# Own keys stored inside the second attention, bias and tree rows loaded at other points of the queue

## What was changed

- The stage that stored the own keys is gone; the same three stores are issued inside the second attention, after the load of the first context rows, and waited for by the queue before the own keys are loaded back.
- In the second attention the context rows of batch 1 are loaded ahead of the query stores, and the queries of batch 1 right behind them.
- In the third layer's experts the 12 `early` transfers are issued one or two per expert, ahead of that expert's weight loads. In the first layer's experts they stay behind all experts.
- The tree's first rows are loaded at the end of the fourth attention's queue program, into space shared with that attention's bias rows; `top_out` is loaded in the tree stage and waited for by TensorE before the first product that reads it.
- The fourth attention's staging buffers lie one half buffer set later, so GpSimd waits for the query stores before its second group instead of before the fourth block of its first.

```diff
-                def load_own(n):
+                def store_own():
+                    z = kept["z"]
+                    for j in range(2):
+                        sp.dma_start(own_rows1.rearrange("(t j) q d -> j q t d", j=2)[j],
+                                     z[j * S:(j + 1) * S, :, :]).then_inc(sg["own_stored"], DMA)
+                    sp.dma_start(own_cols1.rearrange("b p q -> p b q"),
+                                 zt.rearrange("p (b q) -> p b q", q=S)).then_inc(sg["own_stored"], DMA)
+
+                def load_rows(n):
...
                     sp.dma_start(rows_in[j][:, 0:SK // KT, :],
                                  ctx_rows[n].rearrange("(t p) d -> p t d", p=KT)).then_inc(sg[f"rows_loaded_{j}"], DMA)
+                    if n == 0:
+                        store_own()
+                        sp.wait_ge(sg["own_stored"], 3 * DMA)
                     sp.dma_start(rows_in[j][0:S, NT - 1, :], own_rows1[n]).then_inc(sg[f"own_loaded_{j}"], DMA)
                     sp.dma_start(own_cols[j][:], own_cols1[n]).then_inc(sg[f"own_loaded_{j}"], DMA)
-                    if n:
-                        load_q(n)
-
                 if own_keys:
...
-                    load_own(0)
+                    load_rows(0)
+                    load_rows(1)
                     sp.dma_start(select[:], d["negsel"][0:R, 0:R, :]).then_inc(sg["constants"], DMA)
                     store_all_q()
-                    for n in range(1, B):
-                        load_own(n)
+                    load_q(1)
+                    for n in range(2, B):
+                        load_rows(n)
+                        load_q(n)
                     return
...
+                into, of = kept["tree_early"]
+                sp.wait_ge(sg["biased"], GROUPS * R * NP)
+                sp.dma_start(into, of).then_inc(sg["tree_early"], DMA)
+                sp.wait_ge(sg["tree_early"], DMA)
...
-                                if g == 0 and r == R - 1 and j == 0:
+                                if g == 1 and r == 0 and j == 0:
                                     pool.wait_ge(sg["q_product"], 4 * UNITS)
                                     wait_stored(pool, UNITS)
...
                 def step(i, j, two_more, one_more):
+                    e = 2 * i + j
+                    if stats_of is None:
+                        for into, of in early[len(early) * e // E:len(early) * (e + 1) // E]:
+                            sp.dma_start(into, of).then_inc(sg["early_loaded"], DMA)
...
                 emit(sp, before, step)
-                for into, of in early:
-                    sp.dma_start(into, of).then_inc(sg["early_loaded"], DMA)
+                if stats_of is not None:
+                    for into, of in early:
+                        sp.dma_start(into, of).then_inc(sg["early_loaded"], DMA)
...
-        early = row[0:NODES, 0:TREE_P, 0:OUT]
-        rows_of = d_rows = c.dram["tree_rows"].rearrange("(p n) r -> n p r", p=TREE_P)
-        stage_norm(c, c.x, z, zt, early=((early, rows_of[0:NODES, :, 0:OUT]), (top_out[:], d_rows[0:NODES, :, OUT:ROW])))
+        stage_norm(c, c.x, z, zt)
...
+                sp.dma_start(top_out[:], d["tree_rows"].rearrange("(p n) r -> n p r", p=TREE_P)[0:NODES, :, OUT:ROW]).then_inc(
+                    sg["top_out"], DMA)
...
+                pe.wait_ge(sg["top_out"], DMA)
                 pe.wait_ge(sg["masked"], TOP)
...
-                    stage_own_keys(c, z, zt)
```

More of the change, by code:

```diff
@@ L34 @@
 TREE_P, FAN, DEPTH = 4, 4, 5
+TREE_TOP = 4
+TREE_NODES = (FAN ** TREE_TOP - 1) // 3
+TREE_OUT = FAN * D + FAN
+TREE_ROW = TREE_OUT + FAN * D
 G = (FAN ** (DEPTH + 1) - 1) // 3
@@ L353, in stage_row_attention @@
         else:
-            raw = sb("raw", [D, NT * D])
+            raw = kept["raw"]
         p_all = kept["p"] if side is not None else sb("p", [TP, P_SLOTS * NKP])
@@ L364, in stage_row_attention @@
         select = sb("select", [R, R, TP])
-        spread = sb("spread", [D, QW])
-        minus = sb("minus", [D, D])
-        scaled = [sb(f"scaled{b}", [D, QW]) for b in range(2)]
+        spread = kept["spread"] if side is not None else sb("spread", [D, QW])
+        minus = kept["minus"] if side is not None else sb("minus", [D, D])
+        scaled = kept["scaled"] if side is not None else [sb(f"scaled{b}", [D, QW]) for b in range(2)]
         m_fold = kept["m_or_u"][:, 0:H * D].rearrange("p (h d) -> p h d", d=D)
@@ L373, in stage_row_attention @@
             side_rows = side
-            mask_rows = sb("mask_rows", [TP, SK])
+            mask_rows = kept["mask_rows"]
         else:
@@ L1330, in _ @@
             sp.wait_ge(sg["stored"], DMA)
[L1333 to L1345, removed]
 def stage_qkv(c, layer, zt, q_t, k_t, v_ext, wo, wo_bias):
@@ L1803, in step @@
                         if stats_of is not None:
-                            e = i * 2 + j
                             sp.wait_ge(sg["stats"], e + 1)
@@ L2125, with tree_rows, layer3_ffn @@
         -0.82215223, 0.17087277]
-def layer3_ffn(c):
+def tree_rows(c, row):
+    of = c.dram["tree_rows"].rearrange("(p n) r -> n p r", p=TREE_P)
+    return row[0:TREE_NODES, 0:TREE_P, 0:TREE_OUT], of[0:TREE_NODES, :, 0:TREE_OUT]
+def layer3_ffn(c, row):
     with ExitStack() as st:
@@ L2136, in layer3_ffn @@
         W = PAIRS * TREE_P
[L2137 to L2140, removed]
+        ROW = TREE_ROW
+        IN, BIAS, OUT = 0, FAN * D, TREE_OUT
+        TOP, NODES = TREE_TOP, TREE_NODES
         PF = TREE_P * FAN
-        row = sb("row", [128, W, ROW])
         zt = row[:, W // 2 + 2, 0:TOK]
@@ L2457, in program @@
         c.ones = sb("ones", [128, 128])
-        c.ybias = sb("ybias", [TP, D])
         c.ps = st.enter_context(nc.psum_tensor("ps", [128, 8, 512], F32))
@@ L2477, in program @@
             kept = {"n": sb("n_a1", [D, H, D]), "m_or_u": sb("m_or_u_a1", [D, H * D]),
-                    "prologue": sb("prologue_a1", [D, TOK + 3 * B // 2 * 4 * S])}
+                    "prologue": sb("prologue_a1", [D, TOK + 3 * B // 2 * 4 * S]), "z": sb("z_a1", [TP, PAIRS, D])}
             with ExitStack() as inner:
@@ L2481, in program @@
                 w = sb("w_a1", [128, 2, H, D])
-                z = sb("z_a1", [TP, PAIRS, D])
+                z = kept["z"]
                 zt = kept["prologue"][:, 0:TOK]
@@ L2498, in program, with place @@
             sb = alloc(c, third)
-            side_rows = sb("side_rows", [TP, H // 2, SK])
-            p_all = sb("p_a3", [128, 2 * H // 4 * SK])
+            shared = sb("shared", [128, PAIRS * TREE_P * TREE_ROW])
+            at = 0
+            def place(partitions, size):
+                nonlocal at
+                at += size
+                return shared[0:partitions, at - size:at]
+            side_rows = place(TP, H // 2 * SK).rearrange("p (h s) -> p h s", s=SK)
+            p_all = place(128, 2 * H // 4 * SK // 2 + TOK + 3 * B // 2 * 4 * S)
             w = p_all[:, 0:2 * H * D].rearrange("p (k h d) -> p k h d", k=2, h=H)
             z = p_all[0:TP, 2 * H * D:2 * H * D + PAIRS * D].rearrange("p (t d) -> p t d", d=D)
-            kept = {"n": sb("n_a3", [D, H, D]), "m_or_u": sb("m_or_u_a3", [D, H * D]), "p": p_all, "side": side_rows,
-                    "prologue": p_all[:, 2 * H * D + PAIRS * D:]}
+            rows = shared[:].rearrange("p (w r) -> p w r", r=TREE_ROW)
+            kept = {"side": side_rows, "p": p_all, "prologue": p_all[:, 2 * H // 4 * SK // 2:],
+                    "n": place(D, H * D).rearrange("p (h d) -> p h d", d=D), "m_or_u": place(D, H * D),
+                    "raw": place(D, SK // KT * D), "mask_rows": place(TP, SK), "tree_early": tree_rows(c, rows),
+                    "spread": place(D, 4 * TP), "scaled": [place(D, 4 * TP) for _ in range(2)], "minus": place(D, D)}
             if LAST >= 6:
@@ L2511, in program @@
                 stage_row_attention(c, 1.0, False, kept)
-        if LAST >= 8:
-            layer3_ffn(c)
+            if LAST >= 8:
+                layer3_ffn(c, rows)
         stage_store(c)
```

## The program it belongs to

```
x = x + cross_attention_0(norm(x), ctx)
x = x + attention_and_experts_0(norm(x))           # 2 layers, 8 experts each
# second attention: keys are the 1500 context rows and the 56 own rows ("own keys")
x = x + attention_1(ctx, norm(x))                  # kv_input = concat([norm_m(ctx), norm_l(norm(x))])
x = x + ternary_ffn(norm(x))
x = x + attention_2(norm(x), ctx, ctx)
x = x + experts_2(norm(x))                         # 8 experts, capacity routing
# fourth attention: scores + attention_bias (16 heads x 56 x 1500) + mask
x = x + attention_3(norm(x), ctx, bias, mask)
x = x + tree_ffn(norm(x))                          # 4 trees, depth 5, fan 4: only visited nodes count
```

## Where the time went without the edit

| what | value |
|---|---|
| time, median of 3 runs (lowest to highest) | 3466.49 us (3457.34 to 3467.18) |
| the profiled execution's own time, and its span | 3474.73 us, 3472.7 us |
| granted TensorE clock, mean over the span | 0.878 |
| busy: PE, DVE, ACT, POOL | 83%, 64%, 50%, 33% |
| experts of the third layer: one expert | 13.0 us |
| DVE idle at a stage boundary where no transfer is waited for (start of the fourth attention) | 0.44 us |
| start of the second attention's first exponential | 1270.07 us |

### Its profile

The page is one execution under the profiler, slowest core; times in us unless marked ns, Lnnn a source line. Parts: engine busy times, 40 slices in busy tenths (PEclk is TensorE's granted clock), DMA queues, the critical chain, the costliest instruction groups (busy, mean ns, idle before and its releaser), DMA issues. The chain is left out here.

```text
span 3472.7 us, 51634 instructions
## 1 busy us (share of the span) xinstructions
PE 2883.3 (83%) x17169; PEld 2299.4 (66%) x17169; DVE 2239.3 (64%) x5961; ACT 1728.1 (50%) x3702; POOL 1134.1 (33%) x743
## 2 busy tenths in 40 slices
PE   4888888578697869999999974397999999997287
PEld 2445554366465649999999973175788888886186
DVE  4666665453353458888888863514888888885855
ACT  1444444132132248888788741031777777774037
POOL 1676667210020021111111000002666667663052
PEclk6999989678777889999999985597999999998668
DMA  4444431003102341110111000026211111210075
GB/s 107 109 97 112 107 83 31 6 2 88 38 0 68 80 136 31 31 31 16 31 31 31 7 7 13 12 59 186 71 57 53 55 62 54 62 49 18 0 188 158
DMA packets 151621, 206.56 MB, mean 59 GB/s; under 512 B 18043, under 2 KB 119332, under 8 KB 150860
## 3 DMA queue, kind: packets, MB, share of 16 engines
q1 hardware_dynamic: 143180, 173.92, 18.2%
q0 software_dynamic: 8192, 29.48, 3.3%
HBM read 144.93 MB, written 16.06 MB: 46 GB/s over the span
## 5 line engine op out<-in xcount | busy, mean ns | idle before, releaser
L720 POOL TENSOR_TENSOR sb_p_a<-sb_side_rows,sb_mask_rows 112x500 f32<-112x500 f32 x384 | 505.2, 1355 | 708.8 <-DMA sb_mask_rows<-mask 521.6
L753 DVE TENSOR_TENSOR sb_pt_lo<-ps,sb_pt_hi 125x448 fp32r<-125x448 f32 x800 | 495.8, 620 | 243.1 <-ACT sb_pt_hi L659 241.8
L659 ACT ACTIVATE sb_pt_hi<-ps 125x448 fp32r<-125x448 f32 x800 | 433.1, 541 | 281.3 <-PE ps L518 279.5
L506 PE MATMUL ps<-sb_ct_hi,sb_q_hi 128*112 128x500 f32 (+2 forms) x896 | 382.2, 427 | 22.2 <-DVE sb_part_max L767 15.5
L1218 POOL TENSOR_TENSOR sb_p_sum<-sb_p_sum,sb_p 125x896 f32<-125x896 f32 x160 | 335.1, 2094 | 73.2 <-ACT sb_p L1162 60.3
L1242 DVE TENSOR_REDUCE sb_part_max<-ps 112x1 f32<-112x500 f32 x384 | 244.9, 674 | 164.9 <-PE ps L1082 163.5
L507 PE MATMUL ps<-sb_ct_hi,sb_q_lo 128*112 128x500 f32 (+2 forms) x896 | 325.8, 364 | 0.0
L508 PE MATMUL ps<-sb_ct_lo,sb_q_hi 128*112 128x500 f32 (+2 forms) x896 | 325.7, 363 | 0.0
L700 POOL TENSOR_TENSOR sb_rows_in<-sb_rows_in,sb_gb 125x512 f32<-125x512 f32 x48 | 62.0, 1292 | 803.6 <-ACT sb_rows_in L650 803.6
L1162 ACT ACTIVATE sb_p<-ps 125x896 f32<-125x896 f32 x192 | 176.0, 917 | 247.0 <-PE ps L1057 242.0
L535 PE MATMUL ps<-sb_pt_hi,sb_cn_hi 125*128 125x448 f32 x800 | 296.9, 371 | 0.3 <-DVE sb_pt_lo L753 0.2
(11 more groups left out here) (333 smaller groups left out, 5722.4 us busy)
## 6 DMA issues: line engine op xcount, KB each, us to landing
sb_keys<-sb_k_high SPq DMA_DIRECT2D x128, 187.5 KB, 3.9
sb_q_lo<-qk SPq DMA_DIRECT2D x32, 448.0 KB, 3.2
sb_w<-f_w SPq DMA_DIRECT2D x48, 256.0 KB, 3.7
sb_ct<-ctxT SPq DMA_DIRECT2D x16, 750.0 KB
sb_keys<-sb_k_low SPq DMA_DIRECT2D x64, 187.5 KB, 4.0
sb_context<-ctx SPq DMA_DIRECT2D x16, 750.0 KB
sb_rows_in<-ctx SPq DMA_DIRECT2D x16, 750.0 KB
sb_raw<-ctxT SPq DMA_DIRECT2D x16, 750.0 KB, 4.2
```

Source lines behind the costliest of these rows:

```text
L506: pe.matmul(out, q_hi[j][:, rows], ct_hi[j][:, k0:k0 + kn], start=True, stop=False)
L659: act.activation(pt_hi[b][:], ps[0:KT, TURN_BANK + s % 2, 0:QW], ACT.Copy).then_inc(sg["pt_high"], 1)
L720: pool.tensor_tensor(p[slot_of(g, r)][:, k0:k1], side_rows[:, hp, k0:k1], mask_rows[:, k0:k1], ALU.add).then_inc(sg["biased"], 1)
L753: dve.tensor_tensor(pt_lo[b][:], ps[0:KT, TURN_BANK + s % 2, 0:QW], pt_hi[b][:].bitcast(F32), ALU.subtract).then_inc(sg["pt_low"], 1)
```

## Expected

Three places where the whole core stands still for a transfer were taken as the bound: 12.5 + 9.5 + 3 = 25 us, 22 kept, so 3466.5 - 22 = 3444.5 us, range 3433 to 3457.

## Timing with the edit

Run time went down by 0.54%.

| | before | after |
|---|---|---|
| median time (lowest to highest, 14 runs each) | 3466.15 us (3457.18 to 3479.8) | 3443.25 us (3437.57 to 3465.75) |
| ratio of after to before, 95% interval | | 0.9946 (0.9932 to 0.9960) |
| profiled execution: its time, its span | 3474.73 us, 3472.7 us | 3465.75 us, 3462.8 us |

The medians lie 22.9 us apart; by the ratio the change is worth 18.7 us, and by its interval 14 to 24 us. The profiled execution of after is the longest of its 14, so the two spans differ by 9.9 us only. A comparison has to go stage by stage, not by the span.

A forecast was written before the change was run, and what follows sets the result against it.

The forecast's parts named there:

- Experts, 12.5 us forecast: End of the last experts: issuing the twelve queued transfers one or two per expert gives about 12.5 us, experts losing nothing.
- Tree, 9.5 us forecast: Norm ahead of the tree: moving the two loads waited for at its end gives 9.5 us back.
- Second attention, 3 us forecast: Second attention: missing own-keys stage, later fold end and removed ScalarE wait net 8 - 13 + 8 = 3 us back.
- 8 us for the stage of the own keys that goes: Start of the second attention: the stage that stored the own keys goes, 8.47 less 0.44, 8 us back.
- 13 us lost in the fold: Second attention: first query store comes later, three staging buffers are full by about 13 us, fold ends some 13 us later.
- 8 us won because ScalarE no longer waits for the second context rows: Second attention: ScalarE's 11.09 us wait, which held the first exponentials, goes; about 8 us of it should show.
- The first store at 23 us: Second attention: first query store issued 9 + 5.2 + 5.9 + 3 = 23 us after the stage began.
- The allowance for the clock: Whole kernel: 22 of 25 us kept, since an early idle TensorE may restart at half clock after the longer store wait.
- The other side, 3470 us: Second attention: all issues behind row load stall, fold ends over 30 us later, about 3470 us; within 0.3% had chance 0.12.

## Review

### Why the prediction came out right, and what in it was off

The main cause of the measured gain is the removal of two times in which the whole core stood for transfers at a stage's end. Of the 22.6 us that the touched stages show between the profiled executions, 12.6 are at the end of the third layer's experts (223.1 to 210.5 us) and 9.6 at the norm ahead of the tree (18.1 to 8.5 us); the rest, 0.4 us, is the second attention.

- *Experts, 12.5 us forecast.* It was argued that bias rows and fold weights, issued one or two per expert, land while experts compute, and that the experts lose nothing by it. Both held. The stage gave 12.6 us, an expert still takes 13.0 us, and with these loads put back behind the experts VectorE idled 13.70 us at the stage's end and the kernel took 3461.39 us, against 3443.25 with the change.
- *Tree, 9.5 us forecast.* The norm ahead of it gave 9.6 us. With the two loads put back there VectorE idled 8.88 us and the kernel took 3451.87 us. Neither load was waited for by a computing engine at its new place.
- *Second attention, 3 us forecast, 0.4 measured.* Three terms made this: 8 us for the stage of the own keys that goes, 13 us lost in the fold (TensorE's products of the queries with folded weights, each copied by VectorE and stored) because the first query store comes later, and 8 us won because ScalarE no longer waits for the second context rows. The first and the third were right: idle time at the attention's start fell from 8.47 to 0.38 us, and between the fold's end and the first exponential 7.8 us less passed (16.0 to 8.2 us). The mis-sized term is the second: the fold ended 16.0 us later, counted from the stage's start (27.9 to 43.9 us), not 13. Of this, 14.07 us are a wait of TensorE for VectorE, which had its three staging buffers full and itself waited 16.49 us for the first store; the store was issued 14.2 us later than before (23.2 and 9.0 us after the stage's start). The other 1.9 us are slower matmuls: the fold's 64 took 27.31 us before and 29.25 us after, without the wait. 8 - 16 + 8 leaves nothing. With only the rows of the second batch put back behind the query stores the fold ended 9.0 us sooner and the first exponential came 1.4 us sooner than in the changed kernel, and the kernel took 3440.23 us. With the second attention wholly in its old form and the other parts kept, the kernel took 3444.46 us, 1.2 us from the changed one.
- *The first store at 23 us.* It was issued 23.2 us after the stage's start, and this agreement is in part luck. The forecast added 5.2 us of waiting, 5.9 us for one slow issue and 3 us to the 9 us of before. In those 9 us was a slow issue of 5.91 us, for the own keys of the first batch, which took 0.33 us now. In its place the stores of the own keys took 7.5 us to issue (6.89 and 0.60), the wait 5.5 us and the own keys of the second batch 5.88 us.
- *The allowance for the clock.* Of the sum of 25 us, 22 were kept, for a TensorE that restarts slowly behind the store wait. It did: behind the 14.07 us pause it was granted 0.54 of full speed for 6.1 us, nearly all of it at its lower level of 1.2 GHz. But before the change the fold began like this, with 0.52 for 6.3 us and as many matmuls, behind 9.54 us of idle time (columns: start:end, us, busy time and count of PE, PEld, DVE, ACT and POOL, granted clock, DMA share, GB/s; first before, then after):

```profile
1226.10:1232.40 6.30, 6.29 (x9) 3.03 (x10) 3.62 (x16) 0.00 (x0) 0.00 (x0) 0.52 0.24 67
```

```profile
1257.70:1263.80 6.10, 6.10 (x9) 2.97 (x10) 3.90 (x7) 0.00 (x0) 0.00 (x0) 0.54 0.99 329
```

  So only 1.9 us net are left of this cost: the slow start at the fold's beginning became shorter (0.50 up to 1231.0 us, 0.81 in the 4 us after that), and a second one came in its middle. That the total of 22 lies so close to the 22.9 us between the medians is in part luck: the allowance of 3 us covers a fold that was 3 us worse, 1.9 of it slower matmuls and 1.1 a longer wait. The ratio puts the gain at 18.7 us, with 14 to 24 as its interval, and 22 lies inside it.
- *The other side, 3470 us.* It needed a fold that ends over 30 us later, and got 16.0. The own stores did stall behind the first rows as feared there (6.89 us to issue two), but the own loads of the first batch did not, 0.33 us; by then the queue had waited for the stores.

### What to carry to other kernels

Where a stage ends only once its queue has finished its transfers, a large transfer issued late keeps all engines waiting. The time between the last engine's end and the next stage's start is read from the timeline, and here it could be taken at face value (12.96 and 9.97 us idle, 12.6 and 9.6 us won), since the transfers fitted beside what ran earlier. Inside a stage the same didn't hold. The rows of the second batch, loaded ahead of the query stores, took 9.0 us from the fold and gave ScalarE 7.6 us; only the first instruction that needed both, here the first exponential, showed the sum. When stages that no one touched wander by 17 us from execution to execution, compare the touched stages alone, over several executions where there are some: one touched boundary, too, was 2.5 us shorter in a single profile.

### What the runs showed of the hardware that was not expected

- The time to issue a transfer depends on what was issued ahead of it: 28 KB of own keys took 0.33 us to issue when the queue had just waited for its stores, and 5.88 us right behind a 750 KB load of context rows in 512 B pieces; two stores behind such a load took 6.89 us, where the same two took 0.83 us before the change. The Trainium skill's page "DMA: Bandwidth & Descriptors", section "Issuing engines are not separate DMA queues", calls the sequencer's time to initiate a DMA usually small relative to the DMA itself. Here it was not: the 5.88 us of issue stand against 1.9 us from issue to landing for other transfers of 28 KB in the same execution (`sb_queries`, 128 of them). Such issues make up over half of the 23.2 us ahead of the first query store in the changed kernel. What fills up there was not tried.
- The granted clock of TensorE behind the same short pause wasn't the same in each execution. After the experts TensorE had run at 1.00 for its last 11.8 us and then paused 2.52 us, in the changed kernel and also in the one with the tree's loads in its norm; the next matmuls ran at 0.85 in one, a mix of both levels, and at 0.50, the lower level of 1.2 GHz, in the other (windows: start:end, us, busy time and count of PE, PEld, DVE, ACT and POOL, granted clock, DMA share, GB/s; first after, then the other):

```profile
2366.40:2370.40 4.00, 3.99 (x32) 4.00 (x34) 3.62 (x22) 1.46 (x2) 0.00 (x0) 0.85 0.01 4
```

```profile
2354.50:2361.00 6.50, 6.49 (x32) 6.50 (x33) 4.80 (x26) 1.46 (x2) 0.00 (x0) 0.50 0.01 3
```

  The same 32 matmuls took 3.99 and 6.49 us: 2.5 us that a comparison of two single profiles would have credited to the change.
- The first attention, the same code in all six, took from 604.8 to 621.6 us. Its stretch from 450 us to its end was granted 0.89 in the shortest and 0.81 in the longest, with 1055 and 1089 recorded matmuls in it; its first 88 us 0.92 and 0.61 (windows of the shortest, then of the longest):

```profile
12.30:100.00 87.70, 44.81 (x109) 21.51 (x110) 38.23 (x56) 13.23 (x19) 16.26 (x4) 0.92 0.47 118
...
450.00:616.90 166.90, 136.31 (x1055) 79.34 (x1055) 93.39 (x147) 70.08 (x89) 122.94 (x59) 0.89 0.24 53
```

```profile
12.30:100.00 87.70, 45.72 (x98) 21.51 (x98) 36.76 (x54) 12.37 (x19) 15.16 (x3) 0.61 0.45 112
...
450.00:633.70 183.70, 154.61 (x1089) 89.40 (x1088) 98.90 (x153) 72.74 (x92) 127.30 (x61) 0.81 0.22 51
```

  The first 88 us don't decide it: the kernel before was granted 0.61 there and took 608.8 us, the one with the tree's loads in its norm 1.00 and took 610.5. The stretch from 450 us goes with the time: the three shorter executions (604.8 to 610.5 us) were granted 0.86 to 0.89 in it, the three longer ones (617.7 to 621.6) 0.81 or 0.82. That the clock is the cause is not shown. Why one execution is granted more than another stays open.
